# A sorting stage with its norm weight applied to transposed rows, a new order of work, and first expert rows loaded in three transfers

**Trace summary.** One profiled execution on the slowest core, in us unless ns is written; L12 is line 12 of the kernel. 1 busy time (PEld: TensorE's weight loads), 2 busy tenths in 40 slices (PEclk: granted clock), 3 DMA queues, 4 the chain that ended last, 5 costly groups with the idle time before them and its releaser, 6 DMA issues. The chain is left out here.

```text
span 2253.3 us, 33843 instructions; the slowest of 8 cores (2236.5 to 2253.3 us)
## 1 busy us (share of the span) xinstructions
PE 1943.8 (86%) x12162; PEld 1215.7 (54%) x12162; DVE 1528.4 (68%) x3217; ACT 1020.3 (45%) x1526; POOL 808.2 (36%) x943
## 2 busy tenths in 40 slices
PE   5899879999999999995829999999759999538878
PEld 5788732233233333324619898888647777412256
DVE  5787789999999999972834444454337776446543
ACT  3354537778777777774512222122132221116720
POOL 4357864232311212101442334242345542155310
PEclk9999979999999999997759999999869999758979
DMA  4013642222211211105340101000040000343110
GB/s 126 1 64 117 191 131 80 77 64 81 70 35 60 56 39 57 35 16 178 126 152 1 44 22 43 22 27 25 14 132 24 27 19 10 89 122 104 54 40 10
DMA packets 117598, 145.73 MB, mean 65 GB/s; under 512 B 23352, under 2 KB 92216, under 8 KB 116794
## 3 DMA queue, kind: packets, MB, share of 16 engines
q1 hardware_dynamic: 93190, 105.99, 15.0%
q0 software_dynamic: 23168, 36.53, 5.6%
q10 hardware_dynamic: 1076, 1.06, 0.1%
HBM read 94.15 MB, written 49.03 MB: 64 GB/s over the span
## 5 line engine op out<-in xcount | busy, mean ns | idle before, releaser
L1378 ACT ACTIVATE f_fa_probs<-f_fa_score 128x1024 f32<-128x1024 f32 x576 | 562.1, 1023 | 207.6 <-PE f_fa_score L1526 204.9
L1423 DVE TENSOR_REDUCE f_ready_pm<-f_fa_ring 128x1 f32<-128x512 f32 x980 | 611.1, 683 | 21.2 <-PE f_fa_ring L1499 16.8
L1541 PE MATMUL f_fa_acc<-f_fa_probs,f_fa_va 128*32 128x512 f32 (+1 forms) x2112 | 257.2, 559 | 2.5 <-ACT f_fa_probs L1378 1.5
L1526 PE MATMUL f_fa_score<-f_fa_qs,f_fa_ks 64*128 64x512 bf16 (+1 forms) x1408 | 197.8, 384 | 16.0 <-issue 8.8
L1499 PE MATMUL f_fa_ring<-f_fa_ks,f_fa_qs 64*128 64x512 bf16 x704 | 179.0, 395 | 28.6 <-DMA f_fa_qs<-ffn_qk 20.2
L1499 PEld LDWEIGHTS f_fa_ring<-f_fa_ks,f_fa_qs 64*128 64x128 bf16 x704 | 51.0, 93 | 219.6 <-DVE f_ready_pm L1423 127.5
L1280 POOL CAST f_fa_pair<-f_fa_mx 128x16 bf16<-128x16 f32 (+1 forms) x38 | 7.3, 193 | 377.1 <-DVE f_fa_mx L1431 377.1
L2080 POOL TENSOR_TENSOR fe_hl<-fe_v,fe_hh 128x384 fp32r<-128x384 f32 x88 | 88.8, 1016 | 102.6 <-ACT fe_hh L2119 102.4
L2161 DVE SCALAR_TENSOR_TENSOR fe_acc<-fe_ex,fe_row,fe_acc 128x256 f32<-128x256 f32 x132 | 63.9, 484 | 87.4 <-PE fe_ex L2236 84.1
L1526 PE MATMUL f_fa_score<-f_ready_qs,f_ready_ks 64*128 64x512 bf16 (+1 forms) x896 | 122.4, 384 | 0.3
L1526 PEld LDWEIGHTS f_fa_score<-f_fa_qs,f_fa_ks 64*128 64x128 bf16 (+1 forms) x1408 | 70.1, 96 | 78.8 <-issue 23.3
(11 more groups left out here) (477 smaller groups left out, 4769.2 us busy)
## 6 DMA issues: line engine op xcount, KB each, us to landing
ffn_qk<-fr_parts SPq DMA_DIRECT2D x96, 128.0 KB, 2.3
f_fa_raw<-w POOLq DMA_DIRECT2D x20, 512.0 KB, 5.2
fe_row<-sorted_rows SPq DMA_DIRECT2D x11, 780.0 KB, 4.4
f_fa_ks<-ffn_qk SPq DMA_DIRECT2D x52, 128.0 KB
f_fa_qs<-ffn_qk SPq DMA_DIRECT2D x72, 64.0 KB
fr_x<-x SPq DMA_DIRECT2D x8, 512.0 KB, 5.8
after_linear<-fr_x SPq DMA_DIRECT2D x8, 512.0 KB, 3.3
ffn_src<-fr_src SPq DMA_DIRECT2D x8, 512.0 KB, 3.2
```

The lines of the kernel that those rows point to most:

```text
L1378: nc.scalar.activation(probs[n % 4][:, :, :], score[n % 2][:, :, :], ACT.Exp, scale=SCALE).then_inc(exp_done, 1)
L1423: nc.vector.tensor_reduce(pm[:, j % 2, j // 4, j // 2 % 2:j // 2 % 2 + 1], bank(x)[:, :], AX.X, ALU.max).then_inc(ring_read, 1)
L1526: mm = nc.tensor.matmul(score[n % 2][:, h], ks[u % NB][rows, part, k * P:(k + 1) * P], qs[u % NB][rows, part, queries], start=part == 0, s ...
L1541: mm = nc.tensor.matmul(acc[32 * s:32 * s + 32, :], va[u % NB][:, k, h, :], probs[n % 4][:, h, at:at + HQ], start=k == 0, stop=k == KT - 1)
```

**Old kernel.**

| | us |
|---|---|
| median of 3 timed runs | 2263.47 |
| lowest, highest | 2261.19, 2263.9 |
| profiled execution, its own time | 2255.14 |
| profiled execution, span of the slowest core (core 3) | 2253.3 |
| spans of the 8 cores | 2236.5 to 2253.3 |

**Reference program.**

```python
def _rmsnorm(x, w):
    return x * jax.lax.rsqrt(jnp.mean(x * x, axis=-1, keepdims=True) + EPS) * w
...
sa = sa.transpose(0, 2, 1, 3).reshape(Bb, Tt, C) @ Wo
x = _rmsnorm(src + sa, norm1_w)
flat = x.reshape(S, C)
shared = _swiglu(flat @ W_shared_in) @ W_shared_out
g_probs = jax.nn.softmax(flat @ Wg_gate + group_bias, -1)      # 2 groups
g_idx = jnp.argmax(g_probs, axis=-1)
e_logits = flat @ We_gate + expert_bias                         # 4 experts in each group
in_group = e_group[None, :] == g_idx[:, None]
e_probs = jax.nn.softmax(jnp.where(in_group, e_logits, -jnp.inf), -1)
p_expert = e_probs * jnp.take_along_axis(g_probs, g_idx[:, None], axis=1)
topv, topi = jax.lax.top_k(p_expert, TOPK)                      # TOPK = 2
...
h = _swiglu(flat @ W1_shared)
for e in range(E):
    routed = routed + h @ W2_experts[e] * w[:, e:e + 1]
return _rmsnorm(x + shared + routed, norm2_w)
```

**Modification.** The norm's weight is no longer multiplied into the rows by GpSimd (`weigh`, removed). The rows stored are without it. Where the turned rows are split into high and low halves, the weight is a scalar for each partition: ScalarE applies it in its copy, VectorE in its subtraction. `ffn_sorted` does the same, and multiplies the residual `acc` by the weight where it copied it before. The logits get a PSUM bank of their own. On ScalarE and VectorE the heads go ahead of the router's parts, and the router of a group ends a round later; ScalarE scales a group's rows a round earlier. On TensorE `turn_rows` goes ahead of `count` and `turn_logits`. The row numbers, the marks and the running counts are written by GpSimd (`mark`). The last product over counts goes with the last group's counts. In `ffn_sorted` the identity is loaded first, the first 384 rows come in three transfers, and TensorE waits for each of them alone; ScalarE and VectorE wait for the weights of both norms, which are loaded behind the rows.

```diff
-        wo, ident, n1w = sb("wo", [P, CH, C]), sb("ident", [P, P]), sb("n1w", [P, C])
+        wo, ident, n1w = sb("wo", [P, CH, C]), sb("ident", [P, P]), sb("n1w", [P, CH])
...
-        gate_ps, count_ps = ps("gate", [P, 64]), ps("count", [P, 64])
+        lg_ps, small_ps = ps("lg_ps", [10, G]), ps("small", [P, 128])
+        gate_ps, count_ps = small_ps[:, 0:64], small_ps[:, 64:128]
...
         @block.gpsimd
-            def weigh(g):
-                pool.wait_ge(scaled, (g + 1) * K4)
-                x1 = row[:, g % NR, :, 0:C]
-                nc.gpsimd.tensor_tensor(x1, x1, n1w[:, :].rearrange("p (o c) -> p o c", o=1).broadcast_to([P, K4, C]),
-                                        ALU.mult).then_inc(x1_ready, 1)
+            def mark(g):
+                t = slice(g * K4, (g + 1) * K4)
+                if g == 0:
+                    pool.wait_ge(consts, 4 * 16)
+                pool.wait_ge(x_in[g % NR], (g // NR + 1) * 16)
+                nc.gpsimd.tensor_copy(row[:, g % NR, :, 2 * C + EG:ROW], ids[:, t].rearrange("p (k o) -> p k o", o=1
+                                      ).broadcast_to([P, K4, ROW - 2 * C - EG])).then_inc(ids_set, 1)
+                link = Chain(pool, marked, g, MARKS)
+                pool.wait_ge(gate_chain, g * LINKS + MASKED)
+                link(nc.gpsimd.tensor_copy(marks[:, t], mask[:, :, 0]))
+                for n in range(t.start, t.stop):
+                    link(nc.gpsimd.tensor_tensor(counts[:, n + 1:n + 2], counts[:, n:n + 1], marks[:, n:n + 1], ALU.add))
+                link.close()
...
             def step(r, known):
-                if known(r - 2):
-                    weigh(r - 2)
+                if known(r - 4):
+                    mark(r - 4)
+                if known(r - 5):
+                    scatter(r - 5)
                 if known(r - 1):
                     power(r - 1)
-                if known(r - 5):
-                    scatter(r - 5)
...
         @block.scalar
-                    nc.scalar.copy(xh[:, h], x_ps[:, h]).then_inc(xh_ready, 1)
+                    nc.scalar.activation(xh[:, h], x_ps[:, h], ACT.Copy, scale=n1w[:, h:h + 1]).then_inc(xh_ready, 1)
...
             def step(r, known):
-                if known(r - 2):
-                    scale(r - 2)
-                if known(r - 3):
-                    logits(r - 3)
-                    group_exponentials(r - 3)
                 if known(r):
                     turned_heads(r)
...
+                if known(r - 3):
+                    logits(r - 3)
                 if known(r - 1):
                     squares(r - 1)
                 if known(r - 3):
-                    expert_exponentials(r - 3)
+                    group_exponentials(r - 3)
                 if known(r - 2):
                     turned_rows(r - 2)
+                if known(r - 3):
+                    expert_exponentials(r - 3)
+                if known(r - 1):
+                    scale(r - 1)
...
         @block.vector
-                    nc.vector.tensor_tensor(xl[:, h], x_ps[:, h], xh[:, h].bitcast(F32), ALU.subtract).then_inc(xl_ready, 1)
+                    nc.vector.scalar_tensor_tensor(out=xl[:, h], in0=x_ps[:, h], scalar=n1w[:, h:h + 1], in1=xh[:, h].bitcast(F32),
+                                                   op0=ALU.mult, op1=ALU.subtract).then_inc(xl_ready, 1)
...
             def step(r, known):
                 if known(r - 1):
                     add_source(r - 1)
-                routing = route(r - 3) if known(r - 3) else iter(())
-                next(routing, None)
                 if known(r):
                     low_heads(r)
...
-                next(routing, None)
+                if known(r - 4):
+                    route_on(r - 4)
+                    route_on(r - 4)
...
+                    fill_rows(r - 4)
+                if known(r - 3):
+                    running[r - 3] = route(r - 3)
+                    route_on(r - 3)
+                if known(r - 4):
+                    find_places(r - 4)
                 if known(r - 1):
                     mean_square(r - 1)
-                next(routing, None)
+                if known(r - 3):
+                    route_on(r - 3)
                 if known(r - 2):
                     low_rows(r - 2)
-                next(routing, None)
-                if known(r - 3):
-                    fill_rows(r - 3)
-                if known(r - 4):
-                    find_places(r - 4)
...
         @block.tensor
             def step(r, known):
...
                 if known(r - 3):
                     gate(r - 3)
+                if known(r - 2):
+                    turn_rows(r - 2)
                 if known(r - 4):
                     count(r - 4)
                 if known(r - 3):
                     turn_logits(r - 3)
-                if known(r - 2):
-                    turn_rows(r - 2)
...
 def ffn_sorted(nc, sorted_d, out_d, w, res, offsets):
-            load(0)
-            for dst, a in ((ident, w["ident"]), (n2w, w["n2w"].broadcast_to([P, C]))):
+            sp.dma_start(ident[:, :], w["ident"]).then_inc(ident_in, 16)
+            for k in range(S):
+                sp.dma_start(row[:, 0, k], sorted_d[k * P:(k + 1) * P]).then_inc(first_in[k], 16)
+            for dst, a in ((n1w_t, w["n1w_t"]), (n1w, w["n1w"].broadcast_to([P, C])), (n2w, w["n2w"].broadcast_to([P, C]))):
                 sp.dma_start(dst[:], a).then_inc(weights_in, 16)
...
         @block.scalar
+            act.wait_ge(weights_in, 3 * 16)
...
-                    nc.scalar.copy(xh[:, :, :], tp[:, :, 0:W]).then_inc(xh_ready, 1)
+                    for h in range(CH):
+                        nc.scalar.activation(xh[:, h], tp[:, h, 0:W], ACT.Copy, scale=n1w_t[:, h:h + 1]).then_inc(xh_ready, 1)
...
         @block.vector
-            dve.wait_ge(weights_in, 2 * 16)
+            dve.wait_ge(weights_in, 3 * 16)
...
-                        nc.vector.tensor_copy(acc[:, :, :], row[:, s % SLOTS, :, 0:C]).then_inc(acc_set, 1)
+                        nc.vector.tensor_tensor(acc[:, :, :], row[:, s % SLOTS, :, 0:C],
+                                                n1w[:, :].rearrange("p (o c) -> p o c", o=1).broadcast_to([P, S, C]), ALU.mult).then_inc(acc_set, 1)
...
         @block.tensor
-            pe.wait_ge(weights_in, 2 * 16)
+            pe.wait_ge(ident_in, 16)
...
                 for k in range(S):
+                    if s == 0:
+                        pe.wait_ge(first_in[k], 16)
```

More of the change, by code:

```diff
@@ L1661, in _ @@
             load_rows(0)
-            sp.dma_start(n1w[:, :], w["n1w"].broadcast_to([P, C])).then_inc(n1w_in, 16)
+            sp.dma_start(n1w[:, :], w["n1w_t"]).then_inc(n1w_in, 16)
             sp.dma_start(graw[:, :, :], w["wgate"]).then_inc(graw_in, 16)
@@ L1733, in logits @@
                     act.wait_ge(lg_turned, g)
-                nc.scalar.copy(lgT[:, :], x_ps[0:10, 0]).then_inc(lgT_ready, 1)
+                nc.scalar.copy(lgT[:, :], lg_ps[:, :]).then_inc(lgT_ready, 1)
             def turned_rows(g):
@@ L1740, in turned_rows @@
                     act.wait_ge(gate_made, g)
+                else:
+                    act.wait_ge(n1w_in, 16)
                 for h in range(CH):
-                    nc.scalar.copy(xh[:, h], x_ps[:, h]).then_inc(xh_ready, 1)
+                    nc.scalar.activation(xh[:, h], x_ps[:, h], ACT.Copy, scale=n1w[:, h:h + 1]).then_inc(xh_ready, 1)
             def squares(g):
@@ L1841, in route @@
                 link.done(nc.vector.tensor_reduce(gprob[:, :], eg[:, :, :], AX.X, ALU.max))
+                if g:
+                    dve.wait_ge(marked, g * MARKS)
                 link(nc.vector.tensor_tensor(mask[:, :, 0], eg[:, :, 0], eg[:, :, 1], ALU.is_ge))
@@ L1873, in fill_rows @@
                                                op0=ALU.is_lt, op1=ALU.mult).then_inc(row_set, 1)
[L1874 to L1880, removed]
             def find_places(g):
@@ L1885, in find_places, with route_on @@
                 link = Chain(dve, placed, g, 2)
+                dve.wait_ge(marked, (g + 1) * MARKS)
                 link(nc.vector.scalar_tensor_tensor(out=behind[:, t], in0=marks[:, t], scalar=-1.0, in1=back[:, t],
                                                     op0=ALU.add, op1=ALU.mult))
-                dve.wait_ge(counted, g + 1)
+                dve.wait_ge(counted, g + 1 if g + 1 < NG else NG + 1)
+                if g + 1 < NG:
+                    dve.wait_ge(lg_turned, g + 2)
                 link.done(nc.vector.tensor_tensor(place[:, t], count_ps[:, 0:K4], behind[:, t], ALU.subtract))
                 link.close()
+            running = {}
+            def route_on(g):
+                next(running[g], None)
             def step(r, known):
@@ L1904, in step @@
                         nc.vector.tensor_tensor(lo[:, :, :], raw[:, :, :], hi[:, :, :].bitcast(F32), ALU.subtract).then_inc(lo_set, 1)
[L1905 removed]
+                if known(r - 4):
+                    route_on(r - 4)
+                    route_on(r - 4)
```

(50 more changed lines are left out.)

18 lines of the change are left out of this document (7 added, 11 removed).

**Effect.** Change in run time: -0.81%.

| | before, us | after, us |
|---|---|---|
| median, 6 runs each | 2263.09 | 2244.76 |
| slowest core, profiled execution | 2253.3 | 2242.0 |
| spans of the 8 cores | 2236.5 to 2253.3 | 2223.1 to 2242.0 |

The kernel is faster: the ratio is 0.9919, with a 95% interval of 0.9904 to 0.9934, which is 18.3 us, 15 to 22 us by the interval.

What follows compares the result with a forecast made beforehand. The prediction took a ring of waits to bound a sorting round, then an engine at 10.4 us; loop -11, tail -2, experts' start -1 and experts 0 summed to -14 us, giving 2249 us, range 2238 to 2258.

Steps and rivals of the forecast that it cites:

- The ring, and the time of a round: Sorting loop: a ring through logits, router and heads sets 12.0 us a round; opened, 10.4 us, -11 us over seven rounds.
- VectorE's share: Sorting round: VectorE has 9.04 us of work, less about 1.2 us for counts, marks and numbers going to GpSimd.
- The granted clock: Sorting round: TensorE's work was taken as 9.87 us at a clock of 0.72 in bounding the new round.
- The drain: Sorting stage's tail: the scatter's 4.39 us wait shrinks as the last marks stand ahead of it on GpSimd, -2 us.
- The start of the experts: Experts' first turning: TensorE starts sooner, but ScalarE waits for the weights, loaded last, -1 us.
- The experts: Expert steps: the product with the weight replacing the copy costs VectorE more, but TensorE is the full engine, 0 us.

**Why the prediction was right in its time, and wrong in what it was made of.**

The kernel was forecast at 2249 us, 14 us faster, and it took 2244.8, 18.3 us faster. The direction and the range held. But two steps of the sum were off by more than 9 us each, one to either side, and that they cancelled is luck.

**The main cause of the outcome is a sorting loop 20.6 us shorter: 80.9 to 60.3 us, median of 8 cores.** Before, no single ring held a round; TensorE was stopped at several places of it, for the heads, for GpSimd's weighting and for the counts. With the change its idle time in the loop fell from 17.5 to 8.3 us, and its busy time for the same 370 products from 63.6 to 51.6 us, as its granted clock rose from 0.78 to 0.94. Of the 20.6 us, 12.6 go with two moves, the heads ahead of the router and the norm's weight on the turned rows. The rest needs the counts on GpSimd.

**The ring, and the time of a round: mechanism half right, size too small.** The forecast said that a round of 12.0 us was a ring from the logits through the router to the heads, that a round of 10.4 us would be left, set by an engine, and that the loop would lose 11 us. A round took 11.8 us before (the 12.0 held the eight turnings of the last group as well), and 8.8 us after. The failing step is the claim that this ring alone held the round. The forecast took 2.1 us a round out of the ring; TensorE's own wait in the row that it read was 1.04 us. With the heads put ahead of the router alone, the loop lost 5.1 us; with the norm's weight moved from GpSimd to the turned rows alone, 7.6 us; with both, 12.6 us. The forecast had named the weighting only as work taken from GpSimd, and not as 2.4 us between the scaling and the turning of rows, for which TensorE waited 6.0 us in the loop of one core.

**VectorE's share: right in kind, too small.** The forecast counted six small instructions, about 1.2 us a round, off VectorE. With them alone put back on VectorE the loop took 71.4 us instead of 60.3: 11.1 us, 1.6 us a round, more than their own time. VectorE is busy 8.08 of the 8.80 us of a round, so the instructions lengthen it, and TensorE waited for the late counts in three rounds, 7.0 us in all, and VectorE then for TensorE. This is what the part is worth inside the new order; in the old order it was not tried, and it is not to be added to the other two.

**The granted clock: taken as fixed, and it moved.** The bound on the new round was taken from TensorE's 9.87 us of work at a clock of 0.72. But that work is not a constant. Over the loop (median of 8 cores) the clock was 0.78 of full speed before, 0.84 with the heads first, 0.90 with the weight moved, 0.91 with both, 0.94 with the whole change and 0.88 with the counts put back, and in the full round read after the change it was 1.00, that is 2.4 GHz, with 7.46 us of work. With the weight moved alone, 7.3 us of TensorE's busy time went and only 0.7 us of its idle time. So over half of the gain of the loop is the same products at a higher clock. What raised the clock in each kernel, the waits that went or something else, was not separated.

**The drain: right in size, its reason not borne out.** Forecast -2 us, because the last marks would stand ahead of the last but one scatter on GpSimd; measured -2.9 us. That scatter had waited 4.39 us for places and waits 0.61 us now, but GpSimd waits 2.28 us for the last group's mask just ahead of it. With the counts put back on VectorE, so that no mark stands there, the drain was 1.6 us shorter still (39.6 us). Which part of the new order gave the 2.9 us was not tried.

**The start of the experts: wrong by 1.4 us.** Forecast -1 us, measured +0.4 us (gap 15.2 to 15.6 us). TensorE turned the first rows earlier, as said. But ScalarE can't go on until the weights have landed, and behind the rows stand now three loads of 257 KB in all, where two of 192 KB stood: its first copy waited for the second norm's weight. This is read from the trace; no kernel with another order of loads ran.

**The experts: forecast 0, measured +9.1 us.** This is the second failed step. The forecast asked only whether the product into acc makes VectorE longer. It does not: 0.96 us against 0.95. It makes GpSimd longer. With two operands in SBUF the product ran beside the first scatter of the step, which took 1.70 us instead of 1.05; the low halves of the hidden rows came later, and TensorE's wait for them grew from 9.1 to 14.4 us. With the copy put back and nothing else (the residual then lacks the weight), the scatter was back at 1.06 us and the stage at 447.0 instead of 453.9 us: 6.9 of the 9.1 us are shown to be this. The Trainium skill, "SBUF — State Buffer", section "Who interferes with whom", states that a VectorE instruction with two SBUF inputs contends with a GpSimd instruction that reads SBUF, that one with a single SBUF input, outside the 2-port modes, does not, and that the shared port pair is an exclusive lock. The trace agrees with it: the scatter is 1.05 us beside the copy, and beside the product 0.65 us longer, with 0.77 us of overlap. The same section infers that the making of DMA descriptors needs only the write interface, by which such a product would leave a DMA alone; beside it this indirect scatter took 1.70 us, and the measurement decides. The lock itself is not in the trace.

**The addresses, a cost that no one asked for.** The two new tiles lie ahead of the hidden rows and move them by 1056 bytes, so that they begin at an odd multiple of 32 bytes. The 512-column products of the experts took 395 ns instead of 389, and start 0.005 us farther apart. With the new tiles placed last they were back at 389 ns; with the copy into acc put back they stayed at 395, so the placement makes the difference, and not the product. What it costs the kernel is open: the stage was 1.3 us shorter with the tiles last, while a kernel with the experts untouched (only the counts moved back, in the stage before) differed by 1.8 us. Which tile matters, and why, is not shown. No kernel had both the copy and the old placement, so the 2.2 us that the copy leaves of the 9.1 are not shown to be the addresses.

The kernel's own time gained 18.3 us, where the stretches of one profiled execution each sum to -14.0 us in the stages that the change touches. The profiled execution of the kernel before was 8 us below its median (2255.14 and 2263.09 us), and the two profiled executions are 11.1 us apart. The stretch behind the experts, which the change does not touch, varies by itself from 614 to 627 us between cores and executions.

**What to carry to other kernels.**

When a loop over engines shows small waits of several kinds, a ring opened alone gives only a part (5.1 and 7.6 us of 20.6 here). Price the round that is left by the engine that is fullest with all of them gone, and price TensorE's work at both levels of its clock, as its busy time changes when the loop does. An instruction moved for nothing on its own engine can still cost a neighbour: before turning a copy into a product of two SBUF operands on VectorE, look at what GpSimd runs beside it, and who waits for that. New small tiles can be placed behind the operands of the matmuls: here that made the long products 6 ns shorter, with no gain in time that these runs can tell. A load that all further work waits for is worth trying ahead of the large ones; no run here shows what that gives.

**What the runs showed of the hardware.**

- A product of two SBUF operands on VectorE (128x768 f32, 0.96 us) beside an indirect scatter of GpSimd: the scatter takes 1.70 us; beside a copy of the same shape (0.95 us) it takes 1.05 us.
- The same matmuls (128x128 by 512 columns in fp32r) take 389 ns with the stationary operand's tile at byte 143488 and 395 ns with it at 144544 (all tiles placed behind it move too).
- Four dependent additions of one column take 0.74 us on VectorE and 1.00 us on GpSimd. GpSimd, slower but with room, was still the better place for them: a loop of 60.3 us against 71.4.
- TensorE's granted clock over the loop of one core was 0.77 with the engine busy 63.8 of 82.1 us, 0.86 with 58.5 of 75.9 us (the weight moved alone), and 0.93 with 52.2 of 60.3 us, for the same products.
